# Reordering the routing chains of a two-layer gated network, with the norm moved into the convolution's end

**Profiler page.** One profiled execution on the slowest core, in us unless ns is written; L12 is line 12 of the kernel. 1 busy time (PEld: TensorE's weight loads), 2 busy tenths in 40 slices (PEclk: granted clock), 3 DMA queues, 4 the chain that ended last, 5 costly groups with the idle time before them and its releaser, 6 DMA issues.

```text
span 782.3 us, 13801 instructions
## 1 busy us (share of the span) xinstructions
PE 595.2 (76%) x3032; PEld 470.6 (60%) x3033; DVE 507.6 (65%) x1525; ACT 235.7 (30%) x774; POOL 506.9 (65%) x497
## 2 busy tenths in 40 slices
PE   4989995863888778778773678526799999999930
PEld 2544553742667666667653466414799888888820
DVE  5899997496687887787852476367556555555112
ACT  4441110120433433433421355311343333332300
POOL 5889996042577777777764986202468888888750
PEclk9999998556799999999997588757699999999965
DMA  8990012552232322222326941842234444444438
GB/s 277 399 371 0 1 40 122 150 144 57 73 97 83 95 72 85 81 81 88 95 88 231 416 189 49 300 119 45 62 65 77 80 82 79 73 78 75 73 44 322
DMA packets 49522, 96.98 MB, mean 124 GB/s; under 512 B 16964, under 2 KB 38085, under 8 KB 47184
## 3 DMA queue, kind: packets, MB, share of 16 engines
q1 hardware_dynamic: 30256, 62.35, 22.9%
q0 software_dynamic: 19200, 34.21, 19.4%
q10 hardware_dynamic: 32, 0.02, 0.0%
HBM read 71.65 MB, written 32.01 MB: 133 GB/s over the span
## 4 chain that ended last, share of the span: by engine, by line
DVE 26%; PE 21%; issue 19%; POOL 13%; DMA 12%; DVEq 5%; ACT 3%; SPq 1%; POOLq 0%; ACTq 0%
DMA acc<-X,idx_y 5%; PE bank L1021 4%; DVEq L302 3%; DVE scratch L1533 2%; POOL acc L598 2%; POOL fold L514 2%; POOL X L582 2%; PE bank L1047 2%; DVE xn L1484 2%; POOL X L507 2%; DVE found L1487 2%; PE bank L991 2%; DMA X<-table,idx_x 2%; PE bank L1005 1%; DVE vT L1511 1%
## 5 line engine op out<-in xcount | busy, mean ns | idle before, releaser
L598 POOL DMA_INDIRECT acc<-X,idx_y x60 | 95.5, 1592 | 25.0 <-issue 13.8
L582 POOL DMA_INDIRECT scratch<-table,idx_x x80 | 83.6, 1045 | 41.3 <-issue 21.6
L595 POOL DMA_INDIRECT y_table<-scratch,idx_y x80 | 80.6, 1008 | 28.7 <-issue 15.9
L893 PE MATMUL bank<-scratch,toep 128*128 128x512 f32 x192 | 89.0, 611 | 4.9 <-POOL scratch L498 2.3
L1021 PE MATMUL bank<-wts,scratch 128*128 x480 | 85.6, 332 | 2.2 <-issue 1.6
L582 POOL DMA_INDIRECT X<-table,idx_x x60 | 62.8, 1047 | 34.5 <-DVE idx_x L1490 18.0
L1021 PEld LDWEIGHTS bank<-wts,scratch 128*128 128x128 f32 x480 | 78.1, 192 | 6.9 <-issue 6.8
L1030 PE MATMUL bank<-wts,scratch 128*128 x320 | 82.0, 385 | 0.0
L893 PEld LDWEIGHTS bank<-scratch,toep 128*128 128x128 f32 x192 | 35.0, 194 | 48.2 <-issue 34.2
L1030 PEld LDWEIGHTS bank<-wts,scratch 128*128 128x128 f32 x320 | 56.2, 194 | 5.6
L1047 PE MATMUL bank<-wts,scratch 96*128 x240 | 58.4, 388 | 0.2 <-issue 0.2
(11 more groups left out here) (258 smaller groups left out, 1328.5 us busy)
## 6 DMA issues: line engine op xcount, KB each, us to landing
wts<-in_experts SPq DMA_DIRECT2D x4, 3072.0 KB, 20.2
wts<-in_experts SPq DMA_DIRECT2D x4, 2560.0 KB, 9.4
wts<-y_table SPq DMA_DIRECT2D x8, 1024.0 KB, 12.4
table<-big SPq DMA_DIRECT2D x8, 512.0 KB, 3.6
cols<-in_ctx_cols SPq DMA_DIRECT2D x4, 512.0 KB, 8.0
big<-in_ctx_rows SPq DMA_DIRECT2D x4, 512.0 KB, 8.7
wts<-rev SPq DMA_DIRECT2D x4, 512.0 KB, 9.5
acc<-no_row SPq DMA_DIRECT2D x1, 2048.0 KB
```

The costliest lines, as they stand in the source:

```text
L582: g.indirect_dma_start(out=xt[:, p, t, :], out_offset=None, in_=table[m], in_offset=bass.IndirectOffsetOnAxis(ap=idx_x[:, p, t:t + 1], axi ...
L595: g.indirect_dma_start(out=y_table, out_offset=to, in_=y[:, p, t, :], in_offset=None, bounds_check=end, oob_is_err=False).then_inc(s[f"sc{ ...
L598: g.indirect_dma_start(out=acc[t], out_offset=to, in_=y[:, p, t, :], in_offset=None, bounds_check=end, oob_is_err=False, compute_op=ALU.add)\
L893: mm = t_.matmul(bank[n][:, :], toep[:, p, (lh - k) * P:(lh - k + 1) * P], kv[:, p, k, half * 512:(half + 1) * 512], start=(k == 0), stop= ...
```

**Starting point.**

| what | before |
|---|---|
| median of 3 timed runs | 784.35 us (782.77 to 785.36) |
| the profiled execution: its own time, its span | 784.06 us, 782.3 us |
| mean granted TensorE clock over the span (share of full speed) | 0.875 |
| busy share of PE, DVE, POOL, ACT | 76%, 65%, 65%, 30% |
| `prepare(0)`, from the last mixed tile to the starts table | 134.73 to 188.23 us |
| weights chain of layer 1 (four operations after `df` to `cw`) | 526.72 to 529.53 us |
| starts table of layer 1 complete on VectorE | 544.47 us |
| fp32 product of 512 columns, two passes (L893, mostly at the high clock) | 611 ns a pass |
| the same for the mask product L953 at 168.19 us | 2.08 us for its two passes |
| passes of `find_rows` of one tile (L991, layer 1) at 546.87 us, and at 564.28 us | 2.11 us, 0.89 us |

**Task.**

```python
def reference(x, fside_S2_0, ctx_2048, mask, g_xattn, g_ffn, ...):   # x: 16 x 128 x 256
    x = x + tanh(g_xattn[0]) * long_convolution(layernorm(x), k, skip, ctx, ctx)
    x = x + tanh(g_ffn[0]) * moe0(layernorm(x))        # 32 experts, top 4, inner 128
    x = x + tanh(g_xattn[1]) * attention(layernorm(x), ctx, mask)
    x = x + tanh(g_ffn[1]) * moe1(layernorm(x))        # 32 experts, top 8 cut at 0.8, inner 96
    return x

def moe0(x):                                # 2048 tokens
    logits = x @ gate_w.T + gate_b
    topk_logits, topk_idx = top_k(logits, 4)
    weight = softmax(topk_logits)
    ...                                     # clipped SwiGLU of each chosen expert, with biases
    return sum(outs * weight)

def moe1(x):
    probs = softmax(x @ gate_weight.T)
    top_vals, top_idx = top_k(probs, 8)
    ...                                     # keep the first ones up to a share of 0.8, renormalise
    return sum(silu(gate) * up @ down * combine)
```

**Modification.** Twelve of the sixteen tiles get their norm before the last head's convolution is mixed in; the last four follow. The router's 32 columns are streamed four times by a broadcast operand, into four banks in place of one. `keep_warm(n)` issues n products of constants of 512 columns, and stands at the convolution's end, before the mask product, before the expert pipeline and in its first steps. In the routing chain the weights `cw` (and in layer 0 the subtraction that feeds the exponent) move behind the counting and the tile table. All eight copies of `find` go to ScalarE, which also writes `tab_i`; the table products of TensorE move ahead of the wait for those copies.

```diff
@@ -278,7 +278,7 @@
         def by_tiles(eng, m, step, lag):
-            eng.wait_ge(N[m]["tab"], 1)
+            eng.wait_ge(N[m]["tab"], 2)
@@ -727,9 +727,10 @@
                 if m == 0:
-                    std_of(NCH)
+                    std_of(NCH, slice(0, NT - 4))
                     for n in range(0, NT // 2, 2):
+                        if n == 4:
+                            std_of(NCH + 1, slice(NT - 4, NT))
@@ -742,10 +743,12 @@
                 act.wait_ge(s["tbl"], 16 * NCH)
-                for n in range(0, NE // 4, 2):
+                for n in range(NE // 4):
                     act.wait_ge(s["fd"], n + 1)
-                    a.activation(find[:, 4 * n:4 * n + 4, 0:P], bank[n][0:NT, :].rearrange("p (e n) -> p e n", e=4),
+                    a.activation(find[:, 4 * n:4 * n + 4, 0:P], bank[n % 6][0:NT, :].rearrange("p (e n) -> p e n", e=4),
                                  ACT.Copy).then_inc(s["ev"], 1)
+                act.wait_ge(s["tp"], 1)
+                a.activation(tab_i[:, 0:UMAX[m]], bank[6][0:1, 0:UMAX[m]], ACT.Copy).then_inc(s["tab"], 1)
@@ -879,6 +882,12 @@
+            def keep_warm(n):
+                wide = ones[:, :].unsqueeze(1).to_broadcast([P, 4, P])
+                for _ in range(n):
+                    t_.matmul(bank[4][:, :].rearrange("p (c n) -> p c n", c=4), ones[:, :], wide, start=True, stop=True)
@@ -914,6 +923,9 @@
                     conv(h + 1, 1 - p)
+                else:
+                    pe.wait_ge(A["vt"], NT)
+                    keep_warm(4)
@@ -929,6 +941,8 @@
                     wait(pe, s["xv" if n % 2 else "xa"], n // 2 - 1)
+                    if n == 2:
+                        pe.wait_ge(A["mixed"], NT)
@@ -937,18 +951,24 @@
                 s = N[m]
+                def logits_of(t):
+                    return bank[t // 4][:, t % 4 * P:(t % 4 + 1) * P].rearrange("p (n e) -> p n e", n=4)
                         for k in range(KB):
-                            mm = t_.matmul(bank[0][:, t * NE:(t + 1) * NE], xT_all[:, k, t * P:(t + 1) * P],
-                                           rt[m][:, k * NE:(k + 1) * NE], start=(k == 0), stop=(k == KB - 1))
+                            four = rt[m][:, k * NE:(k + 1) * NE].unsqueeze(1).to_broadcast([P, 4, NE])
+                            mm = t_.matmul(logits_of(t), xT_all[:, k, t * P:(t + 1) * P], four,
+                                           start=(k == 0), stop=(k == KB - 1))
                 if m == 0:
+                    pe.wait_ge(A["z"], 4 * NT)
+                keep_warm(7)
@@ -956,10 +976,17 @@
                         pe.wait_ge(s["tt"], 1)
+                    wait(pe, s["ev"], n - 5)
                     for i in range(4):
-                        mm = t_.matmul(bank[n][0:NT, i * P:(i + 1) * P], steps[:, :, 4 * n + i], up[:, 1:1 + P],
+                        mm = t_.matmul(bank[n % 6][0:NT, i * P:(i + 1) * P], steps[:, :, 4 * n + i], up[:, 1:1 + P],
                     mm.then_inc(s["fd"], 1)
+                pe.wait_ge(s["tb"], 1)
+                for n in range(2):
+                    mm = t_.matmul(bank[6 + n][:, 0:UMAX[m]], ones[:, :], one_hot_2[:, n * UMAX[m]:(n + 1) * UMAX[m]],
+                                   start=True, stop=True)
+                mm.then_inc(s["tp"], 1)
@@ -968,11 +995,6 @@
-                pe.wait_ge(s["tb"], 1)
-                for n in range(2):
-                    mm = t_.matmul(bank[6 + n][:, 0:UMAX[m]], ones[:, :], one_hot_2[:, n * UMAX[m]:(n + 1) * UMAX[m]],
-                                   start=True, stop=True)
-                mm.then_inc(s["tp"], 1)
@@ -1069,6 +1091,8 @@
                         find_rows(v - 1, 1 - p, of(1))
+                        if isinstance(v, int) and not over and v < 4:
+                            keep_warm(1)
@@ -1202,7 +1228,7 @@
                 of = slice(first, last)
-                dve.wait_ge(s_sd, 2 if n else 1)
+                dve.wait_ge(s_sd, n)
@@ -1210,11 +1236,10 @@
-            def token_stats(n):
-                link(v.memset(row2[:, :], 0.0))
-                variances(0, NT)
-                inverses(n, 0, NT)
+            def normalise_tiles(first, last):
+                for t in range(first, last):
+                    v.tensor_scalar(kept[:, t, :], X[:, t * D:(t + 1) * D], mv[:, 2 * t:2 * t + 1], rstd[:, t:t + 1],
+                                    ALU.subtract, ALU.mult).then_inc(N[0]["xn"], 1)
@@ -1227,15 +1252,9 @@
                 first, last = c * TPC, (c + 1) * TPC
-                inverses(c, first, last)
+                inverses(1 if c == 0 else 2, first, last)
                                        in1=rstd[:, first:last], op0=ALU.mult, op1=ALU.mult).then_inc(s_shift, 1)
-            def normalise_all(s):
-                for t in range(NT):
-                    v.tensor_scalar(kept[:, t, :], X[:, t * D:(t + 1) * D], mv[:, 2 * t:2 * t + 1], rstd[:, t:t + 1],
-                                    ALU.subtract, ALU.mult).then_inc(s["xn"], 1)
@@ -1307,9 +1328,16 @@
                 stage_a(h, h % 2)
+            variances(0, NT - 4)
+            inverses(2, 0, NT - 4)
+            normalise_tiles(0, 4)
             mix_out(NT - 1, 1)
+            normalise_tiles(4, NT - 4)
             moments(range(NT - 4, NT))
+            variances(NT - 4, NT)
+            inverses(3, NT - 4, NT)
+            normalise_tiles(NT - 4, NT)
@@ -1318,8 +1346,6 @@
                 if m == 0:
-                    token_stats(NCH)
-                    normalise_all(s)
@@ -1331,7 +1357,11 @@
                 if m == 0:
-                    link(v.tensor_tensor(values, logits, rt_bias[:, :].unsqueeze(1).to_broadcast([P, NT, NE]), ALU.add))
+                    for c in range(NCH):
+                        of = bank[c][:, :].rearrange("p (t n e) -> p t n e", t=TPC, n=4)[:, :, 0, :]
+                        last = v.tensor_tensor(values[:, c * TPC:(c + 1) * TPC, :], of,
+                                               rt_bias[:, :].unsqueeze(1).to_broadcast([P, TPC, NE]), ALU.add)
+                    link(last)
@@ -1346,8 +1376,6 @@
-                    v.tensor_tensor(lg[:, :, :], values, over_k(top[:, :, 0], NE), ALU.subtract).then_inc(s["e0"], 1)
-                    dve.wait_ge(s["e0"], 1)
@@ -1377,16 +1405,8 @@
                     .then_inc(s["df"], 1)
-                if m == 0:
-                    dve.wait_ge(s["e1"], 1)
-                cw3 = cw[:, :].rearrange("p (t e) -> p t e", t=NT)
-                link(v.tensor_tensor(cw3, lg[:, :, :] if m == 0 else values, mask3, ALU.mult))
-                link(v.tensor_reduce(row1[:, :], cw3, AX.X, ALU.add))
-                link(v.tensor_scalar(row1[:, :], row1[:, :], 1e-12, None, ALU.max))
-                link(v.reciprocal(row2[:, :], row1[:, :]))
-                link(v.tensor_scalar(row2[:, :], row2[:, :], tg[:, 2 + m:3 + m], None, ALU.mult))
-                v.tensor_tensor(cw3, cw3, over_k(row2[:, :], NE), ALU.mult).then_inc(s["cw"], 1)
+                if m == 0:
+                    v.tensor_tensor(lg[:, :, :], values, over_k(top[:, :, 0], NE), ALU.subtract).then_inc(s["e0"], 1)
@@ -1430,10 +1450,15 @@
                 link(v.memset(find[0:1, :, P + 1:P + 2], 0.0))
-                for n in range(1, NE // 4, 2):
-                    dve.wait_ge(s["fd"], n + 1)
-                    v.tensor_copy(find[:, 4 * n:4 * n + 4, 0:P],
-                                  bank[n][0:NT, :].rearrange("p (e n) -> p e n", e=4)).then_inc(s["ev"], 1)
+                if m == 0:
+                    dve.wait_ge(s["e1"], 1)
+                cw3 = cw[:, :].rearrange("p (t e) -> p t e", t=NT)
+                link(v.tensor_tensor(cw3, lg[:, :, :] if m == 0 else values, mask3, ALU.mult))
+                link(v.tensor_reduce(row1[:, :], cw3, AX.X, ALU.add))
+                link(v.tensor_scalar(row1[:, :], row1[:, :], 1e-12, None, ALU.max))
+                link(v.reciprocal(row2[:, :], row1[:, :]))
+                link(v.tensor_scalar(row2[:, :], row2[:, :], tg[:, 2 + m:3 + m], None, ALU.mult))
+                v.tensor_tensor(cw3, cw3, over_k(row2[:, :], NE), ALU.mult).then_inc(s["cw"], 1)
@@ -1442,7 +1467,6 @@
                 dve.wait_ge(s["tp"], 1)
-                v.tensor_copy(tab_i[:, 0:UMAX[m]], bank[6][0:1, 0:UMAX[m]])
```

More of the change, by code:

```diff
@@ L357, in experts @@
                     sp.dma_start(rows_of[:, :, D + NE:D + 2 * NE], dest).then_inc(N[m]["tbw"], 16)
-                sp.wait_ge(N[m]["tab"], 1)
+                sp.wait_ge(N[m]["tab"], 2)
                 bodies = bodies_of(sp, m)
@@ L1172, in moments @@
                 for t in tiles:
-                    v.bn_stats(stats[:, t, :], X[:, t * D:(t + 1) * D])
+                    ins = v.bn_stats(stats[:, t, :], X[:, t * D:(t + 1) * D])
+                link(ins)
             def constants():
@@ L1301, in stage_a @@
                     dve.wait_ge(A["x"], h - 3)
-                    v.bn_stats(stats[:, h - 4, :], X[:, (h - 4) * D:(h - 3) * D])
```

(5 more changed lines are left out.)

**After the run.** Faster: a run takes 1.2% less time than it did.

The kernel after takes 775.01 us (774.35 to 776.5, four runs) beside 784.5 us (now the median of four runs): a ratio of 0.9879, 95% interval 0.9863 to 0.9896, or 9.5 us less. The profiled execution took 774.35 us with a span of 772.6 us; the mean granted clock rose from 0.875 to 0.921.

A forecast was written before the change was run, and what follows sets the result against it. Each expert layer was taken to be bound by a serial, mostly VectorE chain, not engine throughput or DMA. Gains of about 6 us in layer 0 and 1 in layer 1, from 784.35, gave 777.5 us, range 769.5 to 784.

The forecast's parts named there:

- The weights behind the count: Layer 0's routing chain: weights moved behind the count mostly fill VectorE's wait for the find copies; 3.5 us gained.
- Layer 1's store of the weights: Layer 1: store issues near 537 us, delaying GpSimd's clearing; marks 0 to 2 us later, losing the chain's gain.
- The router stretch: Layer 0's router: four times the columns cost more until the clock rises, then give it back; counted as 0.
- Seven constant products: Layer 0, before the mask product: at two passes of 611 ns they outlast the gap, costing 1 us.
- The norm: Layer 0, ahead of the router products: with twelve tiles done earlier, VectorE is free about 2 us sooner.
- Warm first tiles: First finds at a higher clock: 1.5 us gained in layer 0, about 2 us in layer 1 (passes 0.89, not 2.11 us).

**Why the predicted time held, and which steps under it did not.**

The forecast was 777.5 us with 769.5 to 784 as its range, and 775.0 us was measured. That the sum came out within 2.5 us is in part luck: a gain of 3.5 us was forecast from a cause that gave next to nothing, while the copies handed to another engine had no term in the sum and the router stretch was counted as zero.

**The main cause.** The largest part of the 9.5 us is the shorter VectorE chain ahead of the expert layers, and it is shorter because ScalarE took over the copies of `find` and of the list of experts, while TensorE's table products run beside VectorE's weights. With only those copies and products put back the kernel took 781.1 us (runs from 776.1 to 785.2), 6.1 us more: the chain from the last router transposes to the starts table of layer 0 took 31.3 us in place of 26.8 (30.7 before the change), and in layer 1 the first marks came 2.4 us later. The second part is TensorE's clock: without the constant products and the wide router columns the kernel took 779.4 us, 4.4 us more. Each of the two costs was measured with the other part in place and with the weights late, so they are not to be added; what the copies are worth with the weights early was not run.

**The weights behind the count were to gain 3.5 us in layer 0: wrong.** The prediction saw 4.2 us leave the path ahead of the count and took VectorE's later wait for the copies of `find` as the place to hide them. There was no such wait. Before, VectorE did half of those copies itself, one behind the other, and waited 1.92 us only later, for the table products:

```profile
181.33 2.47 DVE L1435 COPY big<-bank 16x512 f32<-16x512 f32 x4
...
184.17 0.20 DVE L1438 COPY big<-bank 16x32 f32<-16x32 f32 x1 [0.38 <-PE bank L965]
...
186.76 0.41 DVE L1445 CAST tab_i<-bank 1x256 int32<-1x256 f32 x1 [1.92 <-PE bank L973]
```

In the kernel after, ScalarE has made the last copy at 172.18 us, before VectorE is through with the table of tiles at 175.06 us:

```profile
171.59 0.59 ACT L748 ACTIVATE big<-bank 16x512 f32<-16x512 f32 x1 [0.29 <-PE bank L981]
```

What the late weights do fill is a wait for a product that TensorE makes behind the table products, 1.27 us long in the kernel with the weights early in both layers. Against that, the count and five small additions behind it came earlier, into GpSimd's work, and the five took 3.92 us in place of 1.82. So the chain to the starts table of layer 0 took 26.7 us with its weights late and 27.1 us with them early, both with layer 1's weights early, and these two kernels took 770.2 and 769.5 us: the order is worth nothing measurable there. With layer 1's weights late, putting layer 0's back early gave 778.5 us (runs from 775.1 to 781.5) against 775.0, while its trace shows 1.2 us; that stays open. The step that failed is "behind it they mostly fill VectorE's wait for the find copies". The 3.9 us that this stretch did lose came from the copies and the table products, for which the sum had no term.

**Layer 1's store of the weights was to eat up the gain of its chain: right, but that gain too came from the copies.** Counted from the first store of X, layer 1's starts table came 4.1 us earlier (30.6 against 34.7 us; 5 were predicted), but the first marks came 1.3 us later (37.2 against 35.9 us; 0 to 2 were predicted). The store was issued at 531.17 us, 7.5 us after the stores of X ahead of it had all been issued; GpSimd began to clear its buffer 3.3 us later, took 3.51 us, and VectorE, idle for 6.61 us, waited for that. With layer 1's weights alone put back ahead of the count the first marks came 4.8 us earlier and the kernel took 770.2 us. The starts table stood at 30.8 us there, so the late weights had shortened the chain by 0.2 us; with the copies put back it stood at 36.4 us.

**The router stretch was counted as zero: wrong.** It fell from 13.3 to 9.9 us. The prediction expected the wider stream to cost as much in its cold part as it gave back. In the trace the first group costs little more than before (2.08 us for eight passes, against 1.91 us), and from the third group on the granted clock is up and a group of products and transposes takes 1.33 instead of 2.46 us. With the columns streamed once and no constant products the granted clock stayed at 0.50 until the stretch ended, with TensorE busy in 8.00 of 8.00 us, and the stretch took 13.3 us; with the wide columns and no constant products it took 10.3 us. The wide columns are worth 2.5 us of the kernel's time: where the prediction let no engine's throughput bound the kernel, TensorE's bounded this stretch.

**Seven constant products were to cost 1 us ahead of the mask product: wrong place.** They ended at 160.92 us, and the mask came at 163.07. The cost arose elsewhere: the four products ahead of the expert pipeline ran partly at half clock, took 5.65 us, and held back the first find of layer 0, 4.5 us after the starts table in place of 3.0 us without them.

**The norm was to gain 2 us: too much.** By the traces it gained 1.35 us; no run takes it out alone. The work on twelve tiles came before the last head's mix and delayed it (134.51 against 132.89 us), and the last four tiles then went through the whole chain of small operations again.

**Warm first tiles, 1.5 us in layer 0 and 2 us in layer 1: of the right kind, but less.** With all constant products the kernel took 1.85 us less than without them (775.0 against 776.9 us, with intervals that overlap), their own delay of 1.5 us already taken off. In layer 0 their part is lost in the scatter between traces. In layer 1 the stretch from the first marks to the first read of `acc` took 214.1 us, against 215.0 and 215.1 us in the two kernels without them, so they gave about 0.9 us; that the same stretch took 216.65 us before has a cause that no run here shows. The first find of layer 1 did not get faster at all: VectorE waited for the late store, the constant products had ended 5.24 us before, the granted clock was 0.62 from 540 to 546 us, and the find took 2.10 us, as before the change. With layer 1's weights early it took 1.16 us. The kernel after, then that one:

```profile
540.46 2.10 PE L1013 MATMUL bank<-big,scratch 128*128 x8 [5.24 <-DVE scratch L1492]
...
536.23 1.16 PE L1013 MATMUL bank<-big,scratch 128*128 x8 [0.25 <-DVE scratch L1499]
```

**What to carry to other kernels.**

Moving an operation along the chain of one engine gains at most the idle time that this engine has in the new place (1.27 us in layer 0 here, which slower additions took back); giving the operation to another engine took it off the chain, and the profile shows the difference as waits with a releaser. Before an intermediate result is put off, follow everyone who waits for it: here a store, a landing, a clearing and a semaphore hung on the weights, and the 4.8 us that this cost in layer 1 turned a gain of 3.5 us at the first marks (32.45 against 35.9 us, with the weights early) into a loss of 1.3 us. Where TensorE sets the pace of a stretch at a granted clock of 0.50, as the router did here, a wider stream may pay for itself; constant products are best placed so that they end before the engine is wanted again, and not long before: in layer 0 they held back the first find, and in layer 1 they ended 5.24 us too soon for it.

**What the runs showed of the hardware that was not expected.**

TensorE, with no idle time at all in the second part of the router stretch, was not granted the high clock in the kernel that streams the columns once and has no constant products (8.00 us busy of 8.00, clock 0.50); with the wide columns alone added the clock there was 0.88, as a mean over 5 us.

Small VectorE additions of 128x32 values were slowed several times over while GpSimd ran its own additions. Timeline of the kernel after:

```profile
163.81 7.06 POOL L557 TENSOR_TENSOR scratch<-scratch 128x512 f32<-128x512 f32 x5
...
168.41 3.92 DVE L1426 TENSOR_TENSOR cum<-cum 128x32 f32<-128x32 f32 x5
...
170.95 1.11 POOL L561 TENSOR_TENSOR scratch<-scratch,four_f 128x512 f32<-128x512 f32 x1
```

And the chain of waits there, where three of those five additions take 0.94 to 1.33 us and two take 0.20 us:

```profile
168.41 1.17 DVE cum L1426
...
169.60 1.33 DVE cum L1426
...
170.96 0.20 DVE cum L1426
...
171.18 0.94 DVE cum L1426
...
172.14 0.20 DVE cum L1426
```

GpSimd's five additions end at 170.87 us and the one behind them at 172.06 us; the VectorE additions of 1.33 and 0.94 us end at 170.93 and 172.12 us. With layer 0's weights early the same five stood later, mostly clear of GpSimd's, and took 1.82 us together; in layer 1 of the kernel after, where GpSimd adds nothing, they took 1.09 us. So bringing the count forward moved it into GpSimd's work and cost 2.1 us of what it was meant to gain. The Trainium skill, SBUF — State Buffer, section "SBUF: two separate sides", says that a VectorE operation with two SBUF inputs and a GpSimd operation that reads SBUF share a pair of ports as an exclusive lock, held for a whole instruction. The trace agrees, with one addition at 1.33 us where 0.20 us is its own time and the end just behind that of a GpSimd addition.
